# Two graph layers: own x added on TensorE, split index products, part of a gather skipped, and new instruction orders

## What was changed

Own x is no longer added by VectorE. A float32 matmul with a scaled identity (`add_x`) opens each group's PSUM bank, and the row sum is then a plain scaling, for groups 1 and 3 on ScalarE. The one-hot index products use contiguous stationary tiles, take 32 instead of 16 moving columns, and are issued in two parts, with the other operands made in two parts as well. Places of a list that no node fills get an index beyond the bound in the last tile of each list, so that the DMA skips them; the tile is cleared ahead. The loads of the second half of own x come after the first two scan pieces. The orders of all engines' lists are new, with other counts of `keep_awake`.

```diff
-BY_DVE = (11, 9, 8, 10)
+BY_DVE = (10, 10, 10, 8)
...
+NO_NODE = N + 4
...
             load_x(0)
-            load_x(1)
             load_scan(0)
             load_scan(1)
+            load_x(1)
             load_scan(2)
             load_scan(3)
-            sp.dma_start(adj_in[:, :, :], own_adj[:, :, :]).then_inc(adj_landed, 16)
+            load_adj()
...
+        def add_x(g):
+            pe.wait_ge(x_landed[g // 2], 16)
+            pe.wait_ge(x_ident_ready, 1)
+            if g == 1:
+                pe.wait_ge(index_ready, 2)
+            if g == 2:
+                pe.wait_ge(base_read, 2)
+            if g == 3:
+                pe.wait_ge(index_ready, 1)
+            pe.matmul(psum[:, g, :], x_ident[:, :], x_of(g), start=True, stop=False)
 
         def sums(i, g, part):
             p = i // 2
             pe.wait_ge(support_ready, p + 1)
             pe.wait_ge(hi_ready if part is hi else lo_ready, p + 1)
-            if g not in begun and g == 1:
-                pe.wait_ge(index_ready, 2)
-            if g not in begun and g == 2:
-                pe.wait_ge(base_read, 2)
-            if g not in begun and g == 3:
-                pe.wait_ge(index_ready, 1)
             left[g] -= 1
             at = columns_of(p).start + i % 2 * width_of(p) + g * P - rows_of(i).start
-            mm = pe.matmul(psum[:, g, :], part[:, at:at + P], support[:, i, :], start=g not in begun,
-                           stop=(left[g] == 0))
-            begun.add(g)
+            mm = pe.matmul(psum[:, g, :], part[:, at:at + P], support[:, i, :], start=False, stop=(left[g] == 0))
             if left[g] == 0:
                 mm.then_inc(summed[g], 1)
 
@@ -364,12 +372,17 @@
             pe.matmul(total_ps[:, n:n + 1], ones_half[:, :], counted[:, n:n + 1], start=True,
                       stop=True).then_inc(base_ready, 1)
 
-        def indices(n):
-            pe.wait_ge(lanes_ready, n + 1)
-            for t in range(SCAN):
-                mm = pe.matmul(index_ps[n], in_lane[:, n, :, t], node_in_turn[:, n, :, t], start=(t == 0),
-                               stop=(t == SCAN - 1))
-            mm.then_inc(index_made, 1)
+        def indices(n, part):
+            pe.wait_ge(nodes_ready, n + 1)
+            pe.wait_ge(lanes_ready, 2 * n + part + 1)
+            if part == 0:
+                pe.wait_ge(late_cleared, 3)
+                pe.matmul(index_ps[n], ones_half[0:1, 0:LANES], no_node[:, :], start=True, stop=False)
+            for t in range(part * (SCAN // 2), (part + 1) * (SCAN // 2)):
+                mm = pe.matmul(index_ps[n], in_lane[:, n, t, :], in_turn[:, n, :, :, t].rearrange("p two k -> p (two k)"),
+                               start=False, stop=(t == SCAN - 1))
+            if part == 1:
+                mm.then_inc(index_made, 1)
...
-        pe.wait_ge(w_landed[1], 16)
-        keep_awake(pe, 8)
+        pe.wait_ge(w_landed[0], 16)
+        keep_awake(pe, 19)
         w_sum_all()
-        keep_awake(pe, 12)
+        keep_awake(pe, 17)
         transposes(0)
         keep_awake(pe, 4)
         transposes(1)
-        keep_awake(pe, 14)
+        keep_awake(pe, 1)
         bases(0)
-        keep_awake(pe, 8)
-        indices(0)
-        keep_awake(pe, 4)
+        keep_awake(pe, 9)
+        indices(0, 0)
+        indices(0, 1)
+        products(0)
+        products(1)
         transposes(2)
         transposes(3)
-        products(0)
-        products(1)
-        keep_awake(pe, 6)
+        add_x(3)
+        keep_awake(pe, 2)
         bases(1)
-        keep_awake(pe, 2)
+        keep_awake(pe, 1)
         products(2)
+        indices(1, 0)
+        add_x(2)
+        indices(1, 1)
         products(3)
-        indices(1)
-        keep_awake(pe, 3)
+        sums(1, 2, hi)
+        add_x(1)
...
+        add_x(0)
...
-        flag_sum()
-        sums(8, 2, lo)
-        sums(9, 3, hi)
-        sums(8, 3, lo)
+        sums(6, 1, lo)
+        sums(4, 1, hi)
+        sums(7, 1, hi)
         sums(9, 2, lo)
         sums(8, 2, hi)
         sums(9, 2, hi)
+        sums(8, 2, lo)
         sums(10, 2, lo)
+        sums(10, 2, hi)
         sums(11, 2, lo)
         sums(11, 2, hi)
-        sums(10, 2, hi)
+        sums(11, 3, lo)
+        flag_sum()
+        sums(8, 3, hi)
+        sums(10, 3, hi)
+        sums(8, 3, lo)
+        sums(9, 3, hi)
+        sums(0, 3, lo)
+        sums(9, 3, lo)
+        sums(3, 3, lo)
+        sums(2, 3, lo)
         sums(10, 3, lo)
-        sums(9, 3, lo)
         sums(11, 3, hi)
-        sums(11, 3, lo)
-        sums(10, 3, hi)
-        sums(8, 3, hi)
...
+        def row_sum(g):
+            act.wait_ge(summed[g], 1)
+            act.wait_ge(coef_set, 1)
+            act.activation(x1[:, g, :], psum[:, g, :], ACT.Identity, scale=out_scale[:, :]).then_inc(x1_ready[g], 1)
...
+        row_deviation(0)
         scale_products(10)
         scale_products(11)
-        row_deviation(0)
+        row_sum(1)
+        row_above(0)
         row_deviation(1)
-        row_above(0)
         row_above(1)
         row_deviation(2)
+        row_sum(3)
         row_deviation(3)
...
+        def clear_late():
+            dve.memset(late_in[:, FILLED - 1, :], 0.0).then_inc(late_cleared, 1)
...
-        def lanes_of(n, placed):
+        def lanes_of(n, part, placed):
+            half = SCAN // 2
+            wide, tiles = [P, half, LANES], slice(n * SCAN + part * half, n * SCAN + (part + 1) * half)
             dve.wait_ge(tables_ready, 4)
             dve.wait_ge(dve_step, placed)
-            dve.tensor_tensor(in_lane[:, n], across(place_lane, n, LANES), lane_n[:, :, :], ALU.is_equal)
+            dve.tensor_tensor(in_lane[:, n, part * half:(part + 1) * half, :], lane_n[:, :].unsqueeze(1).to_broadcast(wide),
+                              place_lane[:, tiles].unsqueeze(2).to_broadcast(wide), ALU.is_equal).then_inc(lanes_ready, 1)
 
         def nodes_of(n, turned_at):
             dve.wait_ge(dve_step, turned_at)
-            dve.tensor_tensor(node_in_turn[:, n], in_turn[:, n], across(node, 0, TURNS * FILLED),
-                              ALU.mult).then_inc(lanes_ready, 1)
+            dve.tensor_tensor(in_turn[:, n, 0], in_turn[:, n, 1], across(node, 0, TURNS * FILLED),
+                              ALU.mult).then_inc(nodes_ready, 1)
 
         def index_of(n):
             dve.wait_ge(index_made, n + 1)
-            by_turn = index_ps[n].rearrange("p (k h) -> p k h", h=TURNS)
+            taken = index_ps[n].rearrange("p (two k h) -> p two k h", two=2, h=TURNS)
+            step(dve.tensor_scalar(filled[:, :, :], taken[:, 1], float(EMPTY - NO_NODE), None, ALU.mult))
             for h in range(TURNS):
-                ins = dve.tensor_scalar(index[h * LANES:(h + 1) * LANES, n * FILLED:(n + 1) * FILLED], by_turn[:, :, h],
-                                        float(EMPTY), None, ALU.add)
+                ins = dve.tensor_tensor(index[h * LANES:(h + 1) * LANES, n * FILLED:(n + 1) * FILLED], taken[:, 0, :, h],
+                                        filled[:, :, h], ALU.add)
             ins.then_inc(index_ready, 1)
...
         def row_sum(g):
             dve.wait_ge(summed[g], 1)
-            dve.scalar_tensor_tensor(out=x1[:, g, :], in0=psum[:, g, :], scalar=out_scale[:, :],
-                                     in1=x_of(g), op0=ALU.mult, op1=ALU.add).then_inc(x1_ready, 1)
+            dve.tensor_scalar(x1[:, g, :], psum[:, g, :], out_scale[:, :], None, ALU.mult).then_inc(x1_ready[g], 1)
...
         clear_zq()
         invert_scalars()
+        clear_late()
         statistics(0)
+        statistics(1)
         aggregate(0)
-        statistics(1)
-        statistics(2)
-        statistics(3)
+        last_sweep = sweep(0)
         aggregate(1)
-        aggregate(2)
         w_variance()
-        aggregate(3)
         coefficients(0)
-        last_sweep = sweep(0)
         w_coefficients()
-        coefficients(1)
         last_sweep = sweep(1)
         find(0, last_sweep)
+        statistics(2)
         counted_at = count_found(0)
+        aggregate(2)
+        statistics(3)
         place_found(0, counted_at)
+        aggregate(3)
         placed = split_places(0)
+        total_found(0)
         turned_at0 = turns_of(0, placed)
-        lanes_of(0, placed)
         nodes_of(0, turned_at0)
+        lanes_of(0, 0, placed)
+        lanes_of(0, 1, placed)
         last_sweep = sweep(2)
+        coefficients(1)
         index_of(0)
         last_sweep = sweep(3)
         find(1, last_sweep)
         counted_at = count_found(1)
-        total_found(0)
         place_found(1, counted_at)
         placed = split_places(1)
         total_found(1)
         turned_at1 = turns_of(1, placed)
-        lanes_of(1, placed)
+        lanes_of(1, 0, placed)
         nodes_of(1, turned_at1)
+        lanes_of(1, 1, placed)
         bound_support(0)
+        index_of(1)
         lower_halves(0)
-        index_of(1)
...
+        row_sum(0)
+        lower_halves(4)
+        row_statistics(0)
         maximum(4)
```

(144 more changed lines are left out.)

81 lines of the change are left out of this document (46 added, 35 removed).

## The computation

```python
h = jnp.maximum(_layernorm(x, axis=-1), 0.0)
x = x + _L0_gnn_ref(h, adj, ...)
h = jnp.maximum(_layernorm(x, axis=-1), 0.0)
x = x + _L1_gnn_ref(h, adj, ...)

# _L0_gnn_ref
support = jnp.matmul(x / act_delta, weight_q / wgt_delta)
support = jax.nn.relu(support * act_delta * wgt_delta)
support_q = _act_quant(support, act_alpha2, bit)
output = jnp.matmul(adj / adj_scaling_factor, support_q / support_delta)
return output * adj_scaling_factor * support_delta

# _L1_gnn_ref: scores of all pairs but those of the aggregator are masked out
scores = jnp.where(mask[None], -jnp.inf, scores)
scores = scores.at[:, di, di].set(1e-07)
attn = jax.nn.softmax(scores, axis=2)
return (attn.sum(axis=0) / HEADS) @ inst_feature
```

## Baseline

| what | us |
|---|---|
| time, median of 3 runs | 69.21 (68.96 to 69.9) |
| the profiled execution's own time | 69.24 |
| its span on the slowest core (core 1) | 67.4 |
| spans of the 8 cores | 63.7 to 67.4 |
| TensorE busy with matmuls | 47.0 |
| VectorE busy | 44.9 |
| ScalarE busy | 38.7 |
| GpSimd busy | 26.9 |

### Profiler output for the unedited kernel

One profiled execution on the slowest core, in us unless ns is written; L12 is line 12 of the kernel. 1 busy time (PEld: TensorE's weight loads), 2 busy tenths in 40 slices (PEclk: granted clock), 3 DMA queues, 4 the chain that ended last, 5 costly groups with the idle time before them and its releaser, 6 DMA issues.

```text
span 67.4 us, 1053 instructions; the slowest of 8 cores (63.7 to 67.4 us)
## 1 busy us (share of the span) xinstructions
PE 47.0 (70%) x289; PEld 27.3 (40%) x289; DVE 44.9 (67%) x126; ACT 38.7 (57%) x88; POOL 26.9 (40%) x51
## 2 busy tenths in 40 slices
PE   0300919906997199999899999999999999900000
PEld 0200508505774198337395426444546434300000
DVE  2600005999766949503969897699999999699600
ACT  1707980068999920089760275899799957711000
POOL 5988500017559104864004897610906000680000
PEclk9999999999999955559999999999999999996555
DMA  0999899999999710388820473782000000004750
GB/s 0 282 326 185 153 387 396 369 284 328 303 355 354 265 68 5 55 226 295 248 114 0 91 219 157 201 215 61 0 0 0 0 0 0 0 15 169 277 181 10
DMA packets 2523, 11.11 MB, mean 165 GB/s; under 512 B 338, under 2 KB 338, under 8 KB 2130
## 3 DMA queue, kind: packets, MB, share of 16 engines
q1 hardware_dynamic: 1872, 7.87, 36.4%
q0 software_dynamic: 640, 3.15, 16.0%
q10 hardware_dynamic: 2, 0.00, 0.0%
HBM read 9.96 MB, written 1.05 MB: 163 GB/s over the span
## 4 chain that ended last, share of the span: by engine, by line
PE 40%; DVE 31%; DMA 14%; issue 6%; SPq 1%; POOL 1%; ACT 1%; DVEq 0%; POOLq 0%
DMA x_in<-own_x 14%; PE psum L333 13%; DVE x_bn L634 9%; PE psum L352 9%; PE psum L312 8%; PE psum L370 6%; PE psum L322 4%; DVE lo L656 3%; DVE x L769 2%; DVE o_bn L774 2%; DVE in_lane L721 2%; DVE x_lin L645 2%; DVE place L696 1%; DVE x_mv L638 1%; SPq L291 1%
## 5 line engine op out<-in xcount | busy, mean ns | idle before, releaser
L312 PE MATMUL psum<-ones,ident 128*128 128x256 f16 x61 | 12.3, 371 | 3.5 <-DMA w_sb<-weight 3.5
L333 PE MATMUL psum<-wq,xqT 128*128 128x512 f16 x48 | 13.2, 422 | 0.0
L920 POOL DMA_INDIRECT late_in<-nodes,index x8 | 8.1, 1013 | 10.8 <-DVE index L732 9.3
L509 ACT ACTIVATE sr<-psum,sc 128x512 uint16<-128x512 f32 x12 | 8.1, 685 | 6.5 <-PE psum L333 6.4
L352 PE MATMUL psum<-support,lo 128*128 128x512 f16 x32 | 10.4, 380 | 0.1
L312 PEld LDWEIGHTS psum<-ones,ident 128*128 128x128 f16 x61 | 7.7, 135 | 6.4 <-DMA w_sb<-weight 3.6
L352 PE MATMUL psum<-support,hi 128*128 128x512 f16 x32 | 10.2, 379 | 0.0
L634 DVE BATCH_NORM_STATS2 x_bn<-x_in 128x6 f32<-128x512 f32 x4 | 2.6, 682 | 7.4 <-DMA x_in<-own_x 7.4
L333 PEld LDWEIGHTS psum<-wq,xqT 128*128 128x128 f16 x48 | 4.9, 107 | 6.0 <-issue 1.6
L501 ACT ACTIVATE xqT<-psum,byte_top 128x1024 f16<-128x1024 f16 x6 | 6.6, 1108 | 1.2 <-PE psum L322 1.1
L910 POOL TENSOR_SCALAR zq<-late_in,x_lin 128x512 uint8<-128x512 f32 x5 | 5.0, 1003 | 5.6 <-issue 4.9
(11 more groups left out here) (98 smaller groups left out, 75.0 us busy)
## 6 DMA issues: line engine op xcount, KB each, us to landing
scan<-adj_scan SPq DMA_DIRECT2D x2, 1024.0 KB, 14.0
scan<-adj_scan SPq DMA_DIRECT2D x2, 768.0 KB, 16.0
w_sb<-weight SPq DMA_DIRECT2D x2, 512.0 KB, 5.0
x_in<-own_x SPq DMA_DIRECT2D x2, 512.0 KB, 9.7
adj_in<-own_adj SPq DMA_DIRECT2D x1, 1024.0 KB, 19.9
out<-res SPq DMA_DIRECT2D x4, 256.0 KB, 2.8
late_in<-nodes,index POOLq DMA_INDIRECT x8, 5.0
par_row<-scalars ACTq DMA_DIRECT2D x1, 0.0 KB
```

What stands on the lines that cost most here:

```text
L312: pe.matmul(keep_ps, ident[:, :], ones[:, :].bitcast(F16), start=True, stop=True)
L333: mm = pe.matmul(psum[:, I_BANK + i % 2, :], xqT[:, p % 2, i % 2 * FT + c, :], wq[:, c, :], start=(c == 0), stop=(c == FT - 1))
L509: act.activation(sr[:, p % 2, i % 2, :], psum[:, I_BANK + i % 2, :], ACT.Relu, scale=sup_coef).then_inc(sr_ready, 1)
L920: pool.indirect_dma_start(late_in[:, k, :], None, nodes[k // FILLED][:, :], bass.IndirectOffsetOnAxis(ap=index[:, k:k + 1], axis=0)).then_ ...
```

## Expected

The prediction took TensorE to bound the second half and summed -2.0 (earlier start) + 2.0 (own-x products) - 0.8 (give-back) - 1.1 (tail) = -1.9 us, or 67.3 us, range 65.3 to 69.5 us.

## Measured

The kernel now needs 4.1% more time.

The change makes the kernel slower: 72.9 us in the median of four runs (71.51 to 74.07) against 69.08 us before. The ratio is 1.041, with a 95% interval from 1.028 to 1.053. Some executions, of this kernel and of the others, were disturbed: ratios that are given with an interval, and the medians 70.92 and 68.03 us for the last two kernels leave them out, all other medians hold every run, and of the kernel with three moves no run was undisturbed.

What follows compares the result with a forecast made beforehand.

Steps and rivals of the forecast that it cites:

- second prefix earlier: Ahead of TensorE's dense stretch: two transposes, four idle matmuls and the later wait taken out bring the second prefix 2.0 us earlier.
- three own-x products behind it: On TensorE behind the second prefix: each costs two to four times 0.215 us, 1.3 to 2.6 us for three; +2.0 in the sum.
- split index products and filled wait: On TensorE: split index products started on half their operand, and two products filling the wait, give back about 0.8 us.
- tail: From last scaling to last result: group 2 ends 13 sums ahead of the end, its steps off the chain, 1.1 us less.
- TensorE bounds the second half: Between 45.7 and 57.9 us before the change, TensorE is busy for 12.14 of 12.20 us, VectorE for 11.31.
- The first list gains 1.2 us: First list's prefix product stands behind one idle matmul, but two statistics of tile 2 and 3 enter its path: net 1.2 us.
- The way to the other side: Early products' clock halves, float32 takes four passes, second prefix wins nothing: 3.4 us added against 1.9 won, 70.7 us; slower 0.10.

Runs made afterwards that it cites:

- the last two kernels: Changed kernel with old orders from the second prefix on: own x on VectorE, 68.76 us (ratio 0.992); same with the float32 product, 70.78 us (1.027).
- the kernel with three moves: Changed kernel with float16 own-x products, plus first lower halves, deviations(4) and (5), and coefficients(4) and (5) moved earlier: 71.99 us against 69.04.

## Review

### Why the prediction was wrong

Forecast were 67.3 us (65.3 to 69.5) and a faster kernel; measured were 72.9 us and 4.1% more than before. The main cause of the outcome is the float32 own-x products on TensorE, the engine that bounds the second half. From the second prefix product (which numbers the second list's nodes) to the last of its sums with adj it took 32.9 us instead of 28.1 (medians of the eight cores), which outweighs the 2.1 us by which that prefix came earlier. Put into the old orders alone, the products made this stretch 3.1 us longer and the kernel 72.57 us against 69.47; with the loads, early orders, index products and gather of the change, but the old orders from the second prefix on, they made it 2.9 us longer.

They are not all of it. With own x back on VectorE and all else as changed, the stretch still took 30.3 us, mostly by waits that the new late orders leave in it; the ratio was 1.038, but that edit also made the tail 1.5 us longer than the change had it. Only with the products gone and the late orders put back as well did it come to 28.9 us, with a ratio of 0.992.

The working, in the terms of the forecast sum; the products, the give-back and the late orders are measured on core 1, where the clock was 0.99 or more from 28 us on:

| term | forecast, us | measured, us |
|---|---|---|
| second prefix earlier | -2.0 | -2.1 |
| three own-x products behind it | +2.0 | +2.85 |
| split index products and filled wait | -0.8 | +0.4 |
| new late orders | not in the sum | +0.2 |
| second dip of the clock, on six of eight cores | not in the sum | +1.3 |
| tail | -1.1 | -0.4 |
| sum: the last result ends later by | -1.9 | +2.2 |

The last result ended 1.95 us later in the median of the cores, and the time grew by 4.1%, which is 2.8 us; where the other 0.9 us lie stays open.

**TensorE bounds the second half.** Right. In the changed kernel it was busy for 24.52 of 25 us between 38 and 63 us.

**The second prefix product comes 2.0 us earlier, by two transposes, four idle matmuls and a wait taken out.** The size is right (2.1 us in the median, 30.9 to 28.8 us), the working isn't, so part of it is luck. No transposes were taken out. Of the ten idle matmuls ahead of that prefix product eight were (1.56 us of TensorE's time on core 1 before, 0.22 us on core 0 after), an own-x product of 0.92 us was put in, and the first index products began 0.8 us earlier.

**The first list gains 1.2 us.** Too much: its index came 0.35 us earlier (24.9 instead of 25.3 us, medians), though its prefix product came 2.0 us earlier (18.35 instead of 20.34). TensorE's first index products began only 0.8 us earlier (22.5 instead of 23.3 us). The new layout of the one-hot lanes costs VectorE 0.62 us for each half where 0.62 us did for the whole, and on cores 0 and 2 one half took 1.46 us.

**Three float32 products of two to four times 0.215 us, 1.3 to 2.6 us.** The upper end was true for one product at full clock, 0.86 us, and the sum took 2.0. On core 1 the three held TensorE for 1.05, 0.94 and 0.86 us, 2.85 in all, so this term was short by 0.85 us. The Trainium skill, "FP8 and Floating Point Precision", section "TensorE Precision Notes", states that true float32 takes four passes through the array; the traces agree, at 0.86 against 0.215 us.

**The split index products and the two products that fill the wait give back 0.8 us.** This step failed, by 1.2 us. The second list's index products took 0.89 and 0.90 us from start to start, 1.79 together against 1.87 before. Starting on half of the operand won 0.16 us: from the start of VectorE's place to the first of these products it took 1.93 us (30.71 to 32.64, core 0) instead of 2.09 (31.33 to 33.42, core 1 before). The own-x product between the halves filled no wait: on core 0 the second half's lanes were ready at 33.12 us, before the first half's products made room at 33.65, and the own-x product then held TensorE until 34.71. And the wait ahead of them grew from 0.23 to 0.95 us, since only half of the products with the weight that had stood in it were left ahead of the index products; the others were moved behind. On core 1 it took 6.06 us from the second prefix to the first sum, 5.01 without the own-x product, against 4.60 before.

**The dense stretch keeps its density in the new order.** The sum assumed it without saying so. In the changed kernel it nearly did at full clock: 25.5 us on core 1, of which 1.8 us are two own-x products, against 23.5 before, with one wait of 0.48 us (for the normalised values of tile 10) instead of 0.17. But the wide products cover the waits of the new order. With own x back on VectorE TensorE waited 0.9 us on seven of eight cores for the first lower halves, which the new order puts behind the second index, and 0.5 to 1.1 us for tile 10. With float16 products in place of the float32 ones the waits were 0.67 and 0.6 to 1.2 us, and the ratio 1.027. With all late orders put back and the new index and gather parts kept, one wait of 0.37 us is left. Which single position in the orders would do was not found: with three positions moved at once, on top of the float16 products, it took 26.2 us from the first to the last sum.

**The tail is 1.1 us shorter, as group 2's steps are off the chain.** The size was off: 0.4 us (4.3 to 3.9 us on every core's median). Group 2's sums end 11 sums ahead of the end, not 13, and its result is still in the way: it takes 1.44 us instead of 0.75, on all eight cores, and stands ahead of group 3's statistics, whose input ScalarE had finished 0.8 us earlier: on core 0 its scaling ran from 63.52 for 0.69 us, to 64.21, and the statistics began at 64.98. At 0.75 us the result would have been out of the way 0.6 us earlier by these rows (an estimate), which is nearly the rest of the 1.1.

**The way to the other side: the clock falls, float32 costs four passes, nothing is won at the prefix, 70.7 us.** Half of it came. Four passes are right, and the first eight products took 3.3 us (median) at the lower clock, as before (3.4). The prefix did come earlier all the same. The clock also fell where this rival didn't look, around 33 to 39 us on six cores, and from the second prefix to the last sum those took 1.3 us longer than the two others. What made it fall is not shown: TensorE had waited 0.95 us ahead of the index products on core 0 and 0.94 us on core 1, whose clock stayed up. No other kernel here had a clock below 1.00 between 36 us and its last sum. With 33 more idle matmuls the first eight products took 1.9 us on five cores and the second dip was gone, but the median time stayed at 72.91 us (70.88 to 73.48) and the last result ended 0.5 us earlier, so the clock alone doesn't make the difference to the kernel before.

**What the early part is worth** came out smaller in the time than in the trace: with the late orders and own x as before, the last result ended 2.0 us earlier in the profiled execution, and the time was only 0.8% less. The time is that of the slowest of eight cores over all runs; what of the 2 us is lost there was not tried.

### What to carry to other kernels

Work moved onto the engine that bounds the kernel is paid nearly in full there (3.1 of 3.4 us), and a float32 matmul cost four float16 ones here; the engine that it relieves (VectorE, about 0.75 us for each row sum that stayed with it, either way) won nothing by it. A gain at the start of a dense stretch counts only if every wait in the stretch is re-read for the new order: an earlier or lighter start runs into operands that don't come earlier with it, here the lower halves and the normalised values. When one cost covers another's waits, undoing one shows less than it costs, so undo both, and each alone, before either is cleared, and look in the trace whether the edit that undoes it made something else longer.

### What the runs showed of the hardware

VectorE's result of 128x512 float32 with two inputs took 0.75 us alone and 1.44 us while GpSimd ran an addition of the same size. GpSimd's timeline, changed kernel, core 0:

```profile
62.98 1.53 POOL L963 TENSOR_TENSOR res<-h,x 128x512 f32<-128x512 f32 x1 [0.67 <-ACT h L583]
```

The addition ends at 64.51 us; the result began at 63.62 and ended at 65.06 us, so 0.89 of its 1.44 us lie beside the addition and 0.55 behind it. The Trainium skill, "SBUF — State Buffer", section "SBUF: two separate sides", states that a VectorE operation with two SBUF inputs and a GpSimd operation that reads SBUF share a pair of ports as an exclusive lock: whichever starts first has it for the whole instruction, and the other blocks. The trace agrees in kind: GpSimd's addition was there first. It doesn't agree to the end: 0.75 us behind the addition would be 65.26 us, and the result ended at 65.06. No run here took the addition away, but group 3's result, the same operation with GpSimd idle, took 0.75 us.

The one-hot lanes with 32 lanes innermost, built for the contiguous stationary tiles, took VectorE 0.61 and 0.62 us for two halves of 128x448, where the same 128x896 with 28 tiles innermost took 0.62 us.

The contiguous stationary tiles made the weight load of an index product shorter (median 114 ns against 162), and 28 products in one go took 1.71 us to the start of what followed, instead of 1.87 to 1.88, with twice the moving columns. Issued in halves with another product between, they took 1.79 us.
